# Two normalised convolutions of 16 images: the statistics' small steps move to ScalarE, one variance product in place of two, rings of three buffers, and another order of work on VectorE

### What is the reference?

```python
def _L0_conv_ref(x, w_route, b_route, w_experts, bn_gamma, bn_beta, bn_mean, bn_var):
    pooled = jnp.mean(x, axis=(2, 3))
    routing = jax.nn.sigmoid(pooled @ w_route.T + b_route)          # 4 experts
    y = lax.conv_general_dilated(x, w_experts as (4*128, 128, 3, 3), padding 1)
    out = jnp.einsum('beohw,be->bohw', y, routing)
    inv = bn_gamma / jnp.sqrt(bn_var + 1e-5)
    return jax.nn.silu(out * inv + (bn_beta - bn_mean * inv))

def _L1_conv_ref(x, W):
    return lax.conv_general_dilated(x, jnp.sign(W), padding 1)      # 3x3

def _gn(v, G=32, eps=1e-05):                                        # groups of 4 channels
    return (g - mean(g)) / jnp.sqrt(var(g) + eps)

# x: (16, 128, 32, 32) float32
x = x + _L0_conv_ref(_gn(x), ...)
x = x + _L1_conv_ref(_gn(x), L1_conv_W)
```

### What does the change do?

- The variance's scaling, the biases and the routing's value (`zr`) go from VectorE to ScalarE, as `variance`, `bias` and `pooled_plane`; `deviations` also computes the plain deviation and adds the variance and the scaled squared deviation into `spread`, so that `group_vars` is one product in place of two.
- U and xn become rings of three, and the waits for them go back three images.
- Image 0 is loaded in four quarters, two from SyncE's queue and two from ScalarE's; the kernel mix of image 0 is done in four parts, of which the first is one tap.
- Seven and three matmuls on ones stand where nine and four stood.
- VectorE's order: the transform of image t + 1 opens iteration t, the inverse transform and the low part come before the rest of the mix. ScalarE's and TensorE's lists are adapted; the routing's product stands after the high part of the second convolution.

The core of the diff (declarations, semaphores and the `% 2` that become `% RING` are left out):

```diff
 KX_ORDER = (1, 0, 2)
+
+DIRECT_PARTS = ((G1, (1,)), (G1, (0, 2)), (G0, (0, 1, 2)), (G2, (0, 1, 2)))
 TAP_ORDER = (4, 3, 5, 1, 0, 2, 7, 6, 8)
...
-WARM = (9, 4)
+
+RING = 3
+QUARTERS = 4
+WARM = (7, 3)
...
         we = sb("we", [C, E, K, KCO])
-        U = [sb(f"U{p}", [C, K, KCO]) for p in range(2)]
+        U = [sb(f"U{p}", [C, K, KCO]) for p in range(RING)]
         UM = [sb(f"UM{p}", [C, 4, KCO]) for p in range(2)]
         even = sb("even", [C, 2, KCO])
-        xn = [sb(f"xn{p}", [C, PH, W]) for p in range(2)]
+        xn = [sb(f"xn{p}", [C, PH, W]) for p in range(RING)]
         e_rows = sb("e_rows", [C, TILES, TROWS, W])
...
         dev2 = sb("dev2", [C, CHAINS, 2])
+        spread = sb("spread", [C, CHAINS, 2])
...
+        def kernel_part(u, part):
+
+            g, taps = DIRECT_PARTS[part]
+            row = u[:, g, :].rearrange("p (k n) -> p k n", k=K)
+            return row[:, taps[0]:taps[-1] + 1:max(taps[-1] - taps[0], 2) if len(taps) == 2 else 1, :]
...
-            sp.dma_start(img(0)[:, 0:BANK], x_halves[0, 0, :, :]).then_inc(x_half_loaded, 16)
-            sp.dma_start(img(0)[:, BANK:HW], x_halves[0, 1, :, :]).then_inc(x_loaded[0], 16)
+            for q in (0, 2):
+                sp.dma_start(quarter(q), x_quarters[0, q, :, :]).then_inc(x_quarter_loaded[q], 16)
...
+                mm_(gnm(c, a, b), gsum[:], nm[:, c, a:b], start=True, stop=True).then_inc(gnm_ready, 1)
 
             def group_vars(c):
                 a, b = cols(c)
-                if b > IN:
-                    pe.wait_ge(var_in_ready, c + 1)
-                if a == MID:
-                    pe.wait_ge(var_mid_ready, c - LAG + 1)
-                pe.wait_ge(dev2_ready, dev2s(c))
-                mm_(gvar(c, a, b), gmat[:], var[:, c, a:b], start=True, stop=False)
-                mm_(gvar(c, a, b), gmat_hw[:], dev2[:, c, a:b], start=False, stop=True).then_inc(gvar_ready, 1)
+                pe.wait_ge(spread_ready, columns_to(c))
+                mm_(gvar(c, a, b), gmat[:], spread[:, c, a:b], start=True, stop=True).then_inc(gvar_ready, 1)
 
             def route_logits(i):
                 pe.wait_ge(pooled_ready, i + 1)
                 mm_(logits(i), ones[:], pooled[:, i, :], start=True, stop=True).then_inc(logits_ready, 1)
 
-            def direct_part(i, n, half):
-
-                slot, ky = ((G1, 1), (G0, 0), (G2, 2))[n]
-                pe.wait_ge(xn_ready, 1 if i == n == half == 0 else i + 2)
-                pe.wait_ge(mixed, mixes_before(i) + (E - 1) * (n + 1))
+            def direct_part(i, part, half):
+
+                slot, taps = DIRECT_PARTS[part]
+                ky = {G0: 0, G1: 1, G2: 2}[slot]
+                last = part == len(DIRECT_PARTS) - 1
+                pe.wait_ge(xn_ready, 1 if i == part == half == 0 else i + 2)
+                pe.wait_ge(mixed, mixes_before(i) + (E - 1) * (part + 1))
                 r0, r1 = reach(ky, half * (H // 2), (half + 1) * (H // 2), H)
                 rows = direct_bank(i)[:, half, :].rearrange("p (h w) -> p h w", w=W)
-                for kx in KX_ORDER:
+                for kx in taps:
                     c0, c1 = reach(kx, 0, W, W)
                     mm = mm_(rows[:, r0 - half * (H // 2):r1 - half * (H // 2), c0:c1],
-                             U[i % 2][:, slot, kx * C:(kx + 1) * C],
-                             xn[i % 2][:, r0 + ky:r1 + ky, c0 + kx - 1:c1 + kx - 1],
-                             start=(n == 0 and kx == KX_ORDER[0]), stop=(n == K - 1 and kx == KX_ORDER[-1]))
-                if n == K - 1:
+                             U[i % RING][:, slot, kx * C:(kx + 1) * C],
+                             xn[i % RING][:, r0 + ky:r1 + ky, c0 + kx - 1:c1 + kx - 1],
+                             start=(part == 0), stop=(last and kx == taps[-1]))
+                if last:
                     mm.then_inc(direct_ready, 1)
 
...
             pe.wait_ge(gmat_ready, 2)
             group_means(0)
             group_vars(0)
+            route_logits(0)
             group_means(1)
             group_vars(1)
-            route_logits(0)
-            route_logits(1)
             warm(WARM[1])
             direct_part(0, 0, 0)
             direct_part(0, 0, 1)
             direct_part(0, 1, 0)
+            route_logits(1)
+            direct_part(0, 1, 1)
+            direct_part(0, 2, 0)
             group_means(2)
-            direct_part(0, 1, 1)
+            direct_part(0, 2, 1)
             group_vars(2)
-            direct_part(0, 2, 0)
+            direct_part(0, 3, 0)
             route_logits(2)
-            direct_part(0, 2, 1)
+            direct_part(0, 3, 1)
 
             for t in range(1, B + 1):
+                c = t + LAG - 1
                 if t < B:
                     minus_points(t)
                     if t == 1:
-                        group_means(t + LAG - 1)
+                        group_means(c)
                     else:
-                        group_vars(t + LAG - 1)
+                        group_vars(c)
                     plus_points(t)
                     if t == 1:
-                        group_vars(t + LAG - 1)
+                        group_vars(c)
                     end_points(t)
-                    if t + LAG - 1 < B:
-                        route_logits(t + LAG - 1)
                 if t == 1:
                     pe.wait_ge(ws_ready, 1)
                 if t == B:
                 else:
                     sign_half(t - 1, 0, 0)
                     sign_half(t - 1, 0, 1)
+                    if c < B:
+                        route_logits(c)
                     if t == B - 1:
-                        group_means(t + LAG)
+                        group_means(c + 1)
                     sign_half(t - 1, 1, 0)
                     if t < B - 1:
-                        group_means(t + LAG)
+                        group_means(c + 1)
                     else:
-                        group_vars(t + LAG)
+                        group_vars(c + 1)
                     sign_half(t - 1, 1, 1)
 
...
                            accum_out=var[:, c, MID:MID + 1]).then_inc(var_mid_ready, 1)
 
             def deviations(c):
+
+
                 a, b = cols(c)
                 act.wait_ge(gnm_ready, c + 1)
+                if b > IN:
+                    act.wait_ge(nm_in_ready, c + 1)
+                    act.wait_ge(var_in_ready, c + 1)
+                if a == MID:
+                    act.wait_ge(nm_mid_ready, c - LAG + 1)
+                    act.wait_ge(var_mid_ready, c - LAG + 1)
                 for k in range(a, b):
                     activation(dev2[:, c, k:k + 1], gnm(c, k, k + 1), ACT.Square, bias=nm[:, c, k:k + 1],
-                               scale=-1.0).then_inc(dev2_ready, 1)
+                               scale=-1.0 / ROOT_HW).then_inc(dev2_ready, 1)
+                if b > IN:
+                    activation(dev[:, c:c + 1], gnm(c, IN, IN + 1), ACT.Identity, bias=nm[:, c, IN:IN + 1],
+                               scale=-1.0 / ROOT_HW).then_inc(dev_ready, 1)
+                for k in range(a, b):
+                    act.wait_ge(dev2_ready, columns_to(c) - (b - 1 - k))
+                    activation(spread[:, c, k:k + 1], dev2[:, c, k:k + 1], ACT.Identity, bias=var[:, c, k:k + 1],
+                               scale=float(HW)).then_inc(spread_ready, 1)
+
+            def variance(c):
+                a, b = cols(c)
+                act.wait_ge(gvar_ready, c + 1)
+                activation(ve[:, c, a:b], gvar(c, a, b), ACT.Identity, bias=epsilon[:, 0:1],
+                           scale=1.0 / ACT_SCALE ** 2).then_inc(ve_ready, 1)
+
+            def bias(c, k):
+                act.wait_ge(rstd_ready, c + 1)
+                activation(nbias[:, c, k:k + 1], gnm(c, k, k + 1), ACT.Copy,
+                           scale=rstd[:, c, k:k + 1]).then_inc((nbias_mid_ready, nbias_in_ready)[k], 1)
+
+            def pooled_plane(i):
+                act.wait_ge(dev_ready, i + 1)
+                activation(zr[:, i:i + 1], dev[:, i:i + 1], ACT.Copy, scale=rstd[:, i, IN:IN + 1]) \
+                    .then_inc(zr_ready, 1)
 
             def normalise(i):
-                act.wait_ge(nbias_ready, i + 1)
-                if i - 2 >= ND:
-                    act.wait_ge(v_ready, 5 * (rank(i - 2) + 1))
-                elif i - 2 >= 0:
-                    act.wait_ge(direct_ready, 2 * (i - 1))
+                if i - RING >= ND:
+                    act.wait_ge(v_ready, 5 * (rank(i - RING) + 1))
+                elif i - RING >= 0:
+                    act.wait_ge(direct_ready, 2 * (i - RING + 1))
                 normalise_rows(i, 0, H)
 
             def normalise_rows(i, first, last):
-                activation(xn[i % 2][:, 1 + first:1 + last, :],
+                act.wait_ge(nbias_in_ready, i + 1)
+                activation(xn[i % RING][:, 1 + first:1 + last, :],
                            img(i).rearrange("p (h w) -> p h w", h=H)[:, first:last, :], ACT.Identity,
```

(229 more changed lines are left out.)

61 lines of the change are left out of this document (30 added, 31 removed).

### What does the profiler show before the change?

How to read it: one execution, slowest core, us unless ns; L and a number is a source line. 1 busy time by engine, 2 the same in 40 slices (tenths; PEclk the granted TensorE clock), 3 DMA queues, 4 the chain that set the end, 5 groups by cost and what they waited for, 6 DMA issues and landing times.

```text
span 291.0 us, 3911 instructions
## 1 busy us (share of the span) xinstructions
PE 276.5 (95%) x1342; PEld 190.6 (66%) x1342; DVE 255.8 (88%) x492; ACT 185.6 (64%) x297; POOL 41.8 (14%) x56
## 2 busy tenths in 40 slices
PE   7699789968999999999999999999999999999896
PEld 6544574934849586766758595857677685948454
DVE  4794989999999999999999999999999999941832
ACT  2563668458776858676787778586867774645230
POOL 2102001021212121020212121211202121202000
PEclk9689999999999999999999999999999999999999
DMA  7998813144453525545454435254454544411312
GB/s 220 396 362 288 295 75 72 72 73 104 88 98 87 111 93 83 136 72 146 72 125 73 94 90 115 86 94 123 74 144 73 143 63 86 108 39 9 63 72 74
DMA packets 10963, 34.14 MB, mean 117 GB/s; under 512 B 1216, under 2 KB 3008, under 8 KB 10944
## 3 DMA queue, kind: packets, MB, share of 16 engines
q0 software_dynamic: 3888, 14.16, 28.8%
q1 hardware_dynamic: 7056, 19.74, 18.2%
HBM read 11.34 MB, written 15.73 MB: 93 GB/s over the span
## 4 chain that ended last, share of the span: by engine, by line
PE 78%; DVE 9%; issue 6%; ACT 3%; DMA 2%; POOL 1%; SPq 0%; ACTq 0%; DVEq 0%; POOLq 0%
PE pc L437 36%; PE pa L402 12%; PE pb L402 11%; PE pe_ L402 10%; PE pd L392 4%; DMA X<-x 2%; PE ps L377 1%; POOL rstd L315 1%; ACT y L608 1%; DVE halves L731 1%; PE ps L367 1%; DVE sums L841 1%; PE ps L376 1%; PE pd L353 1%; PE pb L437 1%
## 5 line engine op out<-in xcount | busy, mean ns | idle before, releaser
L437 PE MATMUL pc<-lo,ws 128*128 128x496 f16 (+5 forms) x288 | 64.8, 372 | 0.4 <-DVE lo L892 0.4
L781 DVE SCALAR_TENSOR_TENSOR U<-we,route,U 128x1152 f32<-128x1152 f32 x45 | 63.6, 1414 | 0.9
L437 PE MATMUL pc<-hi,ws 128*128 128x496 f16 (+5 forms) x288 | 62.6, 372 | 0.7 <-ACT hi L623 0.5
L437 PEld LDWEIGHTS pc<-hi,ws 128*128 128x128 f16 x288 | 28.0, 101 | 30.3 <-ACT hi L623 1.1
L437 PEld LDWEIGHTS pc<-lo,ws 128*128 128x128 f16 x288 | 28.1, 102 | 28.8 <-DVE lo L892 1.1
L402 PE MATMUL pa<-V,UM 128*128 128x256 f32 (+1 forms) x180 | 41.8, 382 | 0.0
L402 PE MATMUL pb<-V,UM 128*128 128x256 f32 (+1 forms) x180 | 40.6, 375 | 0.1
L402 PE MATMUL pe_<-V,U 128*128 128x256 f32 (+1 forms) x180 | 40.6, 375 | 0.0
L315 POOL TENSOR_TENSOR rstd<-ve,nhalf 128x2 f32<-128x2 f32 (+1 forms) x19 | 16.8, 886 | 159.7 <-DVE ve L745 159.7
L402 PEld LDWEIGHTS pb<-V,UM 128*128 128x128 f32 x180 | 34.2, 190 | 5.7 <-issue 0.8
L402 PEld LDWEIGHTS pe_<-V,U 128*128 128x128 f32 x180 | 34.2, 190 | 3.8
(11 more groups left out here) (98 smaller groups left out, 367.9 us busy)
## 6 DMA issues: line engine op xcount, KB each, us to landing
X<-x SPq DMA_DIRECT2D x15, 512.0 KB, 5.2
out<-X SPq DMA_DIRECT2D x14, 512.0 KB, 2.6
out<-ev POOLq DMA_DIRECT2D x14, 512.0 KB, 5.5
X<-y POOLq DMA_DIRECT2D x13, 512.0 KB, 4.5
we<-w_experts SPq DMA_DIRECT2D x3, 768.0 KB, 8.6
out<-X SPq DMA_DIRECT2D x3, 256.0 KB, 2.0
ws_raw<-w_sign SPq DMA_DIRECT2D x1, 576.0 KB, 11.8
X<-x SPq DMA_DIRECT2D x2, 256.0 KB, 2.8
```

Of the source, the lines that this page charges most:

```text
L437: mm = mm_(rows[:, r0 - first // W:r1 - first // W, c0:c1], ws[:, tap * C:(tap + 1) * C], (hi, lo)[part][i % 2][:, r0 + ky - 1:r1 + ky - 1 ...
L781: v.scalar_tensor_tensor(out=flat(U[i % 2][:]), in0=flat(we[:, e, :, :]), scalar=route[:, i, e:e + 1], in1=flat(U[i % 2][:]), op0=ALU.mult ...
```

### How fast was the old version?

| | before |
|---|---|
| time, median of 3 runs | 292.47 us (292.43 to 293.48) |
| profiled execution's own time | 292.85 us |
| its span | 291.0 us |
| TensorE (PE) busy | 276.5 us, 95% |
| VectorE (DVE) busy | 255.8 us, 88% |
| ScalarE (ACT) busy | 185.6 us, 64% |
| GpSimd (POOL) busy | 41.8 us, 14% |
| mean granted TensorE clock | 0.988 |

### What did the forecast say?

It took TensorE and VectorE, both full from about 80 to 260 us, as the bound. Start 1.3, early waits 3.5 and steady state 2.5, less 0.3 for the tail, gave 7.0 us: 285.5 us, between 281.5 and 289.5 us.

### Did it help?

New time over old: 0.966, so faster.

The changed kernel takes 283.4 us (median of 4 runs, 282.71 to 283.86) against 292.98 us before on the same chip (4 runs): the ratio is 0.966, 95% interval 0.9607 to 0.9712. The profiled execution took 283.86 us, its span 282.1 us against 291.0 us, 8.9 us less.

What follows compares the result with a forecast made beforehand.

Steps and rivals of the forecast that it cites:

- largest term: TensorE's idle time between 31.3 and 80.7 us, 6.0 us in all: 3.5 us counted back.
- The early waits: TensorE idle for 6.0 us between 31.3 and 80.7 us, VectorE behind and ScalarE late with the means; 3.5 us back.
- the routing product's later place: In TensorE's early idle time: the routing product no longer stands where VectorE is late; shares the 3.5 us.
- The rings' part: Rings of three let ScalarE go ahead of the first convolution's end; shares the 3.5 us of early waits.
- The steady state: Two small TensorE products become one, saving 0.15 to 0.2 us an image, some 2.5 us over 14 images.
- both engines must shed work: From about 80 to 260 us TensorE and VectorE are full, so the period of 15.95 us falls only if both shed work.
- VectorE's share: The variance, the biases and the routing's value leave VectorE, an estimated 0.4 us an image.
- The start: First convolution begins near 12.3 us, not 14.00 us; part of 1.7 us lost to low clock, 1.3 us counted.
- The risk that was named: Three more steps of 0.2 to 0.3 us before the variance product; TensorE waits 0.7 us an image: 297 us, slower 0.04.
- the free quarter: ScalarE has a quarter of each period free, so its added steps, some 1.2 us an image, fit.
- The tail: The tail's chain grows by two small steps, 0.3 us at most.

### Why was the prediction right, and which terms were off?

The prediction was 285.5 us with a range of 281.5 to 289.5 us; the kernel took 283.4 us. It named the stretches in which the time would be won, but its largest term was 2.6 us too small and had the wrong part of the change as its cause, and the terms of the start and of the tail erred the other way. That the sum came so close is in part luck.

Times below are those of a profiled execution. Iteration 1 and 2 are the first two iterations of the loop over the images, counted from one start of the transformed convolution to the next; the kernel's span fell by 8.9 us, from 291.0 to 282.1 us.

**The main cause.** 6.1 of the 8.9 us were won in iterations 1 and 2, which take 17.78 and 16.06 us where they took 19.72 and 20.22 us; TensorE's idle time in the two fell from 5.98 to 1.20 us. In iteration 2 the cause is VectorE's new order. The kernel before did the whole mix and the kernel rows of image 3 ahead of the inverse transform of image 2 and the low part of image 1, and TensorE waited for what stood behind them; the low part started 14.07 us after the iteration's start. Now 5.7 us of this work stand behind the low part, which starts 9.11 us after it. With VectorE's old order put back in the changed kernel the low part started at 14.36 us, TensorE waited 3.71 us for it and the iteration took 20.93 us (1.36 us of this by a lower granted clock, 0.58, behind the wait). With all lists kept in the new order, but the small steps, the rings and the two products put back, the low part started at 9.38 us and the iteration took 16.33 us. In iteration 1 the third buffer is a cause at least as large as the gain of 1.94 us: with rings of two it took 20.59 us, as silu of image 0 started at 33.54 us in place of 30.77 us. The parts do not add up there: the old order in the changed kernel also cost it 1.4 us (19.17 us).

**The early waits.** The prediction counted 3.5 us back from VectorE's backlog and the late means, by the rings and by the routing product's later place. The two iterations gave 6.1 us. The rings' part was right. The routing product's later place is not enough: with it kept, but VectorE's old order restored, iteration 2 was as slow as ever. What it is worth by itself was not run. The step that failed was to give VectorE's own order no share, although most of what TensorE waited for stood in that order behind work that nobody waited for yet.

**The steady state.** It was put at 0.15 to 0.2 us an image from one variance product less; the period, one image's share of the steady state, fell from 15.95 to 15.73 us, 0.22 us, together 2.65 us over twelve images against 2.5 us predicted over fourteen. With a second product put back the period was 15.95 us again. The statement that both engines must shed work held on both sides: one product less in the kernel before, with VectorE's steps left there, brought the period only to 15.89 us in the mean (292.39 us against 293.27 us), and the small steps put back on VectorE in the changed kernel brought it to 16.04 us with one product less in place (288.54 us in all). VectorE's share was put at 0.4 us; its busy time in a period fell from 15.67 to 15.13 us, which leaves it some 0.6 us idle where it had 0.3.

**The start.** The direct convolution was to begin near 12.3 us and to give 1.3 us; it began at 13.24 us and gave 0.8 us. The step that failed was to look at the kernel mix alone. The mix's first tap needed three multiply-adds that began at 10.57 us, but TensorE's own line ended later: it takes image 1's chain first, and then three matmuls on ones, from 11.82 to 13.24 us. Image 1's mean is written at 9.90 us where it was at 8.16 us, as its statistics on VectorE now stand around image 0's routing value. What the start gained owes as much to the single product: with two, it began at 14.28 us, later than before. The tap-by-tap mix, the quarters and the number of matmuls on ones were not run by themselves.

**The risk that was named.** Three more small steps of ScalarE ahead of the variance product were the way to a slower kernel. (Its price of 297 us is a little low for its own terms: 285.5 us, 14 waits of 0.7 us and half of the 4.8 us won up to iteration 2 give 297.7 us.) In the steady state these steps end 0.62 us ahead of the product, and the inverse transform's earlier place brings silu and the variance forward. With VectorE's old order in the changed kernel the risk comes true: TensorE waits 8.4 us in 13 places for ScalarE's last step and the kernel takes 299.85 us, slower than before. The steps are not enough for that: the kernel before, with its old order and two more of them, waited for the last one 2.1 us in 3 places. ScalarE had the free quarter that the prediction read; its busy time in a period went from 11.88 to 13.25 us.

**The tail.** Put at 0.3 us for two small steps more, the stretch from the last iteration's start to the end grew by 0.65 us, and it was another cause that did it. Most of it is one wait of 0.58 us at the last iteration's variance product, where no other work covers it:

```profile
253.00 1.22 DVE L929 TENSOR_TENSOR X<-y,X 128x1024 f32<-128x1024 f32 x1
...
254.25 1.15 ACT L567 ACTIVATE junk_mid<-X,nm 128x1024 f32<-128x1024 f32 x1 [6.32 <-DVE X L929]
...
256.25 0.38 PE L395 MATMUL ps<-spread,gmat 128*128 128x1 f32 x2 [0.58 <-ACT spread L589]
```

ScalarE waits 6.32 us for VectorE to add image 14, which the new order moved into the last iteration, behind the kernel rows: it starts 0.03 us after that iteration's start, where it started 5.28 us ahead of it (257.24 against 262.52 us). With VectorE's old order in the changed kernel, the small steps still on ScalarE, there was no such wait and the tail took 28.3 us against 29.1 us.

### What carries over to other kernels?

When two engines are full in the steady state, a saving on one is worth next to nothing until the other sheds work too: here 0.05 us an image alone and 0.22 us together. In the start-up, ask of each in-order list what stands ahead of the piece that another engine waits for and is itself needed only later. Here two multiply-adds, the even rows and the kernel rows moved behind the low part, and some 4 us were won, once, while the work of a period stayed the same. And test a change of several parts by taking each part out of the whole, not only by adding it to the old kernel: taken out of the changed kernel, VectorE's order cost 16 us, the moved steps 5, the single product 4 and the third buffers 3, while the lists' order and the start without the other three were worth 0.9 us of 293.

### What did the runs show of the hardware beyond the expected?

**GpSimd's power behind a VectorE mix.** The power on 128x2 elements takes 0.71 us in some periods and 1.8 to 2.0 us in others, when it starts at nearly the same time as VectorE's multiply-add of 128x1152 elements. It took 0.71 us when it started 0.03 us ahead of the multiply-add, 2.00 us when it started 0.01 us ahead, and 1.82 us when it started 0.16 us behind it. The changed kernel, the usual case, then a rarer one:

```profile
162.31 0.71 POOL L337 TENSOR_TENSOR rstd<-ve,nhalf 128x2 f32<-128x2 f32 x1 [7.17 <-ACT ve L595]
162.34 1.41 DVE L837 SCALAR_TENSOR_TENSOR U<-we,route,U 128x1152 f32<-128x1152 f32 x1
...
146.59 2.00 POOL L337 TENSOR_TENSOR rstd<-ve,nhalf 128x2 f32<-128x2 f32 x1 [7.90 <-ACT ve L595]
146.60 1.41 DVE L837 SCALAR_TENSOR_TENSOR U<-we,route,U 128x1152 f32<-128x1152 f32 x1
```

In the slow cases the power ends some 0.57 us after the mix (146.60 + 1.41 = 148.01, and 146.59 + 2.00 = 148.59; with the steps on VectorE, 163.62 + 1.41 = 165.03 and 163.78 + 1.82 = 165.60), which is near the 0.55 us that the 128x1 power takes with VectorE idle, at 7.73 us. The Trainium skill, SBUF — State Buffer, section "SBUF: two separate sides", says that VectorE with two SBUF inputs and a GpSimd operation that reads SBUF take a shared port pair in turns, each for its whole instruction. The slow rows agree with it: the small operation ended only after the large one. The fast row does not show such turns: the two overlapped from 162.34 to 163.02 us, and the multiply-add took its usual 1.41 us. So where a small GpSimd step lies in a chain, it matters which VectorE instruction is placed next to it.

**The granted clock at the start.** In the changed kernel the record shows a granted clock of 1.00 from 13 to 16 us, the 2.4 GHz level (TensorE was busy for 1.73 of the 5 us from 5 to 10 us); but the weight loads there take 0.34 us and step by 0.85 us, and from 16.5 us on 0.19 us and 0.42 us:

```profile
14.95 0.34 PEld L412 LDWEIGHTS pd<-xn,U 128*128 128x128 f32 x1 [0.52 <-issue]
15.81 0.34 PEld L412 LDWEIGHTS pd<-xn,U 128*128 128x128 f32 x1 [0.52 <-issue]
16.52 0.19 PEld L412 LDWEIGHTS pd<-xn,U 128*128 128x128 f32 x1 [0.38 <-issue]
16.94 0.19 PEld L412 LDWEIGHTS pd<-xn,U 128*128 128x128 f32 x1 [0.23 <-issue]
```

The kernel before showed the same pace up to 16.1 us, with a granted clock of 0.50 in the record from 10 to 16 us; ahead of it TensorE had stood idle for half of the stretch from 5 to 10 us (2.50 of 5 us busy). The rows' step halves from 0.85 to 0.42 us, and the same 0.34 us loads stand where the kernel before has 0.50 on record. So TensorE ran at the lower level, 1.2 GHz, in the changed kernel too, whatever its record of the clock says. The earlier start was thus spent partly at half pace: the first eight matmul records after the start (four products) took 4.9 us in the changed kernel. The Trainium skill, TensorE: Matmul & The Clock Gate, section "Wait — 56ns, not 53.3ns?", gives a 512-column matmul 426.7 ns at 1.2 GHz and 215.7 ns at 2.4 GHz, a ratio of 1.98. The rows' step from 0.85 to 0.42 us agrees with it.
